# Wider value matmuls, padded cross queries, and a query spread issued by another engine, in a fused attention, Mamba and cross-attention kernel

**Trace summary.** The page is one execution under the profiler, slowest core; times in us unless marked ns, Lnnn a source line. Parts: engine busy times, 40 slices in busy tenths (PEclk is TensorE's granted clock), DMA queues, the critical chain, the costliest instruction groups (busy, mean ns, idle before and its releaser), DMA issues.

```text
span 1589.0 us, 26010 instructions
## 1 busy us (share of the span) xinstructions
PE 1416.8 (89%) x8392; PEld 1224.8 (77%) x8392; DVE 1170.2 (74%) x2161; ACT 1057.4 (67%) x2549; POOL 635.1 (40%) x514
## 2 busy tenths in 40 slices
PE   3667799999999999999999999999999999998776
PEld 2667687887878797888879797888879797877564
DVE  2847786959697886969597886959697887955531
ACT  2546657767686867768686867768686767763621
POOL 3446352535345352535345352535345352621000
PEclk8569889999999999999999999999999999999975
DMA  6001101110101000110101101110101101000000
GB/s 215 14 20 31 50 1 27 48 28 28 47 27 41 32 20 26 46 26 27 46 27 37 36 20 26 45 28 27 46 27 33 40 20 26 33 7 34 33 8 7
DMA packets 33065, 53.99 MB, mean 34 GB/s; under 512 B 5249, under 2 KB 23169, under 8 KB 30721
## 3 DMA queue, kind: packets, MB, share of 16 engines
q1 hardware_dynamic: 25216, 28.19, 5.6%
q10 hardware_dynamic: 7808, 25.30, 5.2%
HBM read 40.76 MB, written 4.33 MB: 28 GB/s over the span
## 4 chain that ended last, share of the span: by engine, by line
PE 62%; DVE 15%; ACT 10%; issue 7%; ACTq 3%; POOL 1%; DMA 1%; SPq 0%; DVEq 0%; POOLq 0%
PE mamba L1025 13%; PE ffn L1145 7%; PE ffn L1025 7%; PE scores L1096 5%; PE cross L1025 4%; PE attn_out L1115 4%; PE cross L1065 3%; PE mamba L1191 3%; PE turned L1058 3%; PE cross L1249 3%; ACTq L537 2%; DVE e L812 2%; ACT q L532 2%; PE cross L1058 2%; DVE xh L785 2%
## 5 line engine op out<-in xcount | busy, mean ns | idle before, releaser
L454 POOL TENSOR_TENSOR dec<-e,distg 128x512 f32<-128x512 f32 x128 | 166.9, 1304 | 444.1 <-DVE e L812 286.9
L443 POOL TENSOR_TENSOR dec<-dec,m 128x512 f32<-128x512 f32 x128 | 142.3, 1112 | 110.3 <-DVE m L827 110.3
L457 POOL TENSOR_TENSOR dec<-dec,rz 128x512 f32<-128x512 f32 x128 | 161.2, 1259 | 47.9 <-DVE rz L817 40.4
L899 DVE SCALAR_TENSOR_TENSOR acc<-mamba,convw,acc 128x254 f32<-128x254 f32 (+2 forms) x288 | 115.4, 469 | 87.5 <-ACT acc L615 87.5
L812 DVE TENSOR_TENSOR_SCAN e<-keep,e 128x516 f32<-128x516 f32 x128 | 168.3, 1315 | 0.1
L549 ACT ACTIVATE e<-scores,m 128x128 f32<-128x128 f32 x512 | 145.2, 373 | 18.5 <-DVE m L807 18.5
L1096 PEld LDWEIGHTS scores<-k,q0m 128*128 128x128 f32 x1024 | 142.5, 201 | 7.7 <-issue 0.6
L1115 PEld LDWEIGHTS attn_out<-v,e 128*128 128x128 f32 x1024 | 133.4, 199 | 16.9 <-issue 10.2
L1096 PE MATMUL scores<-k,q0m 128*128 128x128 f32 x1024 | 142.5, 285 | 0.0
L1025 PE MATMUL mamba<-xnT,win 128*128 128x256 f32 x384 | 115.2, 462 | 30.5 <-ACT xnT L601 30.0
L1115 PE MATMUL attn_out<-v,e 128*128 128x17 f32 x1024 | 132.4, 262 | 8.4 <-DVE att L835 3.9
(11 more groups left out here) (180 smaller groups left out, 3581.6 us busy)
## 6 DMA issues: line engine op xcount, KB each, us to landing
decay_all<-decay_d ACTq DMA_DIRECT2D x16, 1024.0 KB, 4.7
q0m<-q ACTq DMA_DIRECT2D x64, 128.0 KB, 2.4
xT<-in_xT SPq DMA_DIRECT2D x16, 256.0 KB, 2.6
cT<-in_cR SPq DMA_DIRECT2D x16, 256.0 KB, 2.9
xin<-in_x SPq DMA_DIRECT2D x16, 256.0 KB, 2.7
cTc<-in_cT SPq DMA_DIRECT2D x16, 256.0 KB, 2.6
out<-co SPq DMA_DIRECT2D x16, 256.0 KB, 2.2
win<-in_win SPq DMA_DIRECT2D x1, 1288.0 KB
```

Of the source, the lines that this page charges most:

```text
L443: V.tensor_tensor(out_, in_, m.unsqueeze(2).broadcast_to([P, 4, P]), ALU.subtract).then_inc(done.sem, 1)
L454: V.tensor_tensor(d, e0[:, u % 2, :, 0:P], heads(distg[:, u % 4, :]), ALU.mult).then_inc(distanced.sem, 1)
L457: V.tensor_tensor(d, d, rz[:, u % 2, :].unsqueeze(2).broadcast_to([P, 4, P]), ALU.mult).then_inc(normed.sem, 1)
L899: V.scalar_tensor_tensor(o, x_[:, :, 0:P - back], convw[:, m, k:k + 1], o, ALU.mult, ALU.add).then_inc(tap_done.sem, 1)
```

**Starting point.**

| what | before |
| --- | --- |
| time, median of 3 (lowest to highest) | 1583.86 us (1583.35 to 1585.25) |
| the profiled execution: its time / its span | 1590.81 us / 1589.0 us |
| TensorE busy, share of the span | 1416.8 us, 89% |
| VectorE busy | 1170.2 us, 74% |
| ScalarE busy | 1057.4 us, 67% |
| GpSimd busy | 635.1 us, 40% |
| granted TensorE clock, mean | 0.902 |
| chain that ended last: TensorE / VectorE / ScalarE / issue / ScalarE's queue | 62% / 15% / 10% / 7% / 3% |

**Task.**

```python
# block 0: attention with a distance decay, 16 heads of 16, then a feed-forward net
q, k, v = proj(query, Wk, bk), proj(key, Wk, bk), proj(values, Wv, bv)
scores = einsum('bhqd,bhkd->bhqk', q, k) / sqrt(dk)
p = softmax(where(allow, scores, NEG)) * allow
dist = sqrt(clip((p.sum(-1) - cumsum(p)) * abs(i - j), 0))
scores = scores * clip(exp(dist * -softplus(gammas)), 1e-5, 1e5)
out = einsum('bhqk,bhkd->bqhd', softmax(where(allow, scores, NEG)), v)
x = layer_norm(query + out @ Wo.T + bo)
x = layer_norm(x + relu(x @ W1.T + b1) @ W2.T + b2)

# block 1: a Mamba-2 block (scan over 128 tokens), then cross-attention, 8 heads of 32
h = x + rms(y * silu(z)) @ out_proj_w
q = (layer_norm(h, ca_ln_w, ca_ln_b) @ Wq)      # k = enc @ Wk, v = enc @ Wv
p = softmax(where(pad_mask, -1e9, q k^T / sqrt(32)))
out = h + (p v) @ Wo
```

**Modification.** Five things change. The value matmuls move the columns of several neighbouring heads at once (6 x 17 = 102 columns in place of 17 in the first block, 3 x 33 = 99 in place of 33 in the second); each leaves its own head's columns first, and the columns behind them are overwritten by the matmuls that follow. The cross queries stand in a tile of four zero-padded copies, so that the cross score matmuls take 128 rows and not 64; the layer norm's weight and bias are applied when the turned tokens leave PSUM, and no longer folded into `wq1` and a query bias. The transfers of the query spread are issued by SyncE instead of ScalarE, but for the first pair. `xh3` shares the memory of `co` and `res`. Nearly all positions in `AT` are set anew.

```diff
-    "qp": 1, "q": 0, "kp": 2, "k": 1, "vp": 28, "v": 30, "score": 5, "max1": 7, "take": 12, "exp1": 11, "scan": 14,
+    "qp": 1, "q": 2, "kp": 2, "k": 1, "vp": 21, "v": 29, "score": 5, "max1": 6, "take": 12, "exp1": 9, "scan": 14,
...
-        v0 = sb("v0", [P, PAIR, H0, DH0 + 1])
+        v0 = sb("v0", [P, PAIR, H0 + WIDE0 - 1, DH0 + 1])
...
-        q1 = sb("q1", [P, KC, 2, T2])
+        q1 = sb("q1", [P, KC, 4, T2])
...
+        def spread_q(queue, p):
+            queue.wait_ge(q_ready.sem, q_ready.at(p, 1))
+            for j in range(4):
+                queue.dma_start(q0m[32 * j:32 * (j + 1), :, 2 * j:2 * j + 2, :],
+                                q0[32 * j:32 * (j + 1), :, :, :]).then_inc(q_spread.sem, 16)
...
                 eng.wait_ge(v_proj.sem, v_proj.at(i - 1, 1))
                 load_a(i)
+                spread_q(eng, i)
                 load_c(i - 2, False)
                 load_x(i, False)
                 store(i - LAGS)
...
-                    act.wait_ge(q_ready.sem, q_ready.at(p, 1))
-                    for j in range(4):
-                        act.dma_start(q0m[32 * j:32 * (j + 1), :, 2 * j:2 * j + 2, :],
-                                      q0[32 * j:32 * (j + 1), :, :, :]).then_inc(q_spread.sem, 16)
+                    if isinstance(p, int) and p == 0:
+                        spread_q(act, p)
...
-                    S.activation(flat(xh3T), cross[:], ACT.Copy).then_inc(xh3T_ready.sem, 1)
+                    for c in range(KC):
+                        last = S.activation(xh3T[:, c, :], cross[:, c * T2:(c + 1) * T2], ACT.Identity,
+                                            bias=lb_c[:, c:c + 1], scale=lw_c[:, c:c + 1])
+                    last.then_inc(xh3T_ready.sem, 1)
...
-                    for c in range(KC):
-                        for par in range(2):
-                            last = S.activation(q1[:, c, par, :], cross[:, c * T2:(c + 1) * T2], ACT.Identity,
-                                                bias=qb1[:, c, par:par + 1], scale=half32[:, par:par + 1])
+                    for n_ in range(4):
+                        rows_ = slice(DH1 * n_, DH1 * (n_ + 1))
+                        last = S.activation(q1[rows_, :, n_, :], cross[rows_, :].rearrange("q (c t) -> q c t", c=KC),
+                                            ACT.Copy, scale=1.0 / math.sqrt(DH1))
...
-                        last = M.matmul(attn_out[:, hd * (DH0 + 1):(hd + 1) * (DH0 + 1)],
-                                        e1[:, u % 2, n_ * P:(n_ + 1) * P], v0[:, b, hd, :], start=True, stop=True)
+                        at_ = hd * (DH0 + 1) + (n_ // 2) * GAP0
+                        last = M.matmul(attn_out[:, at_:at_ + WIDE0 * (DH0 + 1)], e1[:, u % 2, n_ * P:(n_ + 1) * P],
+                                        v0[:, b, hd:hd + WIDE0, :].rearrange("q n d -> q (n d)"), start=True, stop=True)
...
-                    score(cross, q1, k1, 64 * (v % 2), 64, v // 2, first=False).then_inc(scored3.sem, 1)
+                    b, jj = divmod(v, 2)
+                    for n_ in range(4):
+                        last = M.matmul(cross[:, n_ * P:(n_ + 1) * P],
+                                        q1[:, n_ // 2, 2 * jj + n_ % 2, b * P:(b + 1) * P],
+                                        k1[:, n_ // 2, b * P:(b + 1) * P], start=False, stop=n_ == 3)
+                    last.then_inc(scored3.sem, 1)
...
-                        last = M.matmul(cross[:, n_ * (DH1 + 1):(n_ + 1) * (DH1 + 1)],
-                                        e3[:, 0, n_ * P:(n_ + 1) * P], v1[:, b, hd, :], start=True, stop=True)
+                        last = M.matmul(cross[:, n_ * (DH1 + 1):(n_ + WIDE1) * (DH1 + 1)], e3[:, 0, n_ * P:(n_ + 1) * P],
+                                        v1[:, b, hd:hd + WIDE1, :].rearrange("q n d -> q (n d)"), start=True, stop=True)
```

More of the change, by code:

```diff
@@ L19 @@
+import math
 from contextlib import ExitStack
@@ L46 @@
 H1, DH1 = 8, 32
+WIDE0, WIDE1 = 6, 3
+GAP0 = (WIDE0 - 1) * (DH0 + 1)
 EPS = 1e-5
@@ L59 @@
 AT = {
-    "qp": 1, "q": 0, "kp": 2, "k": 1, "vp": 28, "v": 30, "score": 5, "max1": 7, "take": 12, "exp1": 11, "scan": 14,
-    "recip": 16, "dist": 14, "log": 20, "root": 20, "eff": 21, "dec": 23, "max2": 24, "less2": 22, "turn": 27,
[5 rows of a table removed]
-    "dt_raw": 149, "dt_pos": 155, "dt_abs": 149, "dt_exp": 150, "dt_log": 153, "sp": 156, "decay": 157,
[9 rows of a table removed]
-    "co": 208, "t_co": 236, "coT": 235, "wo1": 241, "res": 242,
+    "qp": 1, "q": 2, "kp": 2, "k": 1, "vp": 21, "v": 29, "score": 5, "max1": 6, "take": 12, "exp1": 9, "scan": 14,
+    "recip": 17, "dist": 10, "log": 19, "root": 20, "eff": 21, "dec": 23, "max2": 23, "less2": 16, "turn": 27,
[5 rows of a table added]
+    "dt_raw": 143, "dt_pos": 147, "dt_abs": 144, "dt_exp": 145, "dt_log": 148, "sp": 150, "decay": 150,
[9 rows of a table added]
+    "co": 208, "t_co": 238, "coT": 237, "wo1": 241, "res": 247,
 }
@@ L118, in build @@
         half16 = sb("half16", [P, 2])
-        half32 = sb("half32", [P, 2])
         wk0 = sb("wk0", [P, KC, D])
@@ L133, in build @@
         qb0 = sb("qb0", [P, KC, 2])
-        qb1 = sb("qb1", [P, KC, 2])
         b1 = sb("b1", [P, FM])
@@ L217, in build @@
         cTc = sb("cTc", [P, KC, T2])
-        xh3 = sb("xh3", [P, PAIR, D])
         k1 = sb("k1", [P, KC, T2])
-        v1 = sb("v1", [P, PAIR, H1, DH1 + 1])
+        v1 = sb("v1", [P, PAIR, H1 + WIDE1 - 1, DH1 + 1])
         st3 = sb("st3", [P, PAIR, 6])
@@ L231, in build @@
         co = sb("co", [P, PAIR, D])
-        res = co
+        res = xh3 = co
         scores = [bank("scores0"), bank("scores1")]
@@ L353, in build @@
             (dtb[:], a["dt_bias"]), (nega[:], a["A_log"]), (eye4[:], a["eye4"]), (dskip_r[:], rows(a["D_skip"], HM)),
-            (mask8[:], rows(a["mask"], P)), (half32[:], a["half32"]),
+            (mask8[:], rows(a["mask"], P)),
             (lw_c[:], a["ca_ln_w"]), (lb_c[:], a["ca_ln_b"]), (wq1[:], a["wq1"]),
@@ L416, in _ @@
             V = nc.gpsimd
+            V.memset(q1[:].rearrange("q c n t -> q (c n t)"), 0.0)
             V.memset(q0m[:].rearrange("q c n t -> q (c n t)"), 0.0)
@@ L674, in cross_ @@
                     act.wait_ge(v1_proj.sem, v1_proj.at(p, 1))
-                    S.activation(v1[:, :, :, 0:DH1], cross[:].rearrange("q (b n d) -> q b n d", b=PAIR, d=DH1),
+                    S.activation(v1[:, :, 0:H1, 0:DH1], cross[:].rearrange("q (b n d) -> q b n d", b=PAIR, d=DH1),
                                  ACT.Copy).then_inc(v1_ready.sem, 1)
@@ L760, in set_up_normed @@
                     set_up_biases()
-                step(V.tensor_scalar(wq1[:, c, :], wq1[:, c, :], lw_c[:, c:c + 1], None, ALU.mult))
                 step(V.tensor_scalar(raw_w1[c], raw_w1[c], ln1w_c[:, c:c + 1], None, ALU.mult))
@@ L767, in set_up_biases @@
                 dve.wait_ge(set_up.sem, n[0])
-                for c in range(KC):
-                    for par in range(2):
-                        step(V.tensor_tensor(qb1[:, c, par:par + 1], cross[:, c:c + 1], half32[:, par:par + 1], ALU.mult))
                 step(V.tensor_tensor(b1[:], b1[:], cross[:, KC:KC + FM], ALU.add))
@@ L799, in attention @@
                     dve.wait_ge(v_proj.sem, v_proj.at(p, 1))
-                    V.tensor_tensor(v0[:, :, :, 0:DH0], attn_out[:].rearrange("q (b n d) -> q b n d", b=PAIR, d=DH0),
+                    V.tensor_tensor(v0[:, :, 0:H0, 0:DH0], attn_out[:].rearrange("q (b n d) -> q b n d", b=PAIR, d=DH0),
                                     bv_r[:].rearrange("q (n d) -> q n d", d=DH0).unsqueeze(1).broadcast_to([P, PAIR, H0, DH0]),
@@ L829, in attention @@
                     if at(t, f"out{b}"):
-                        o = attn_out[:, 0:H0 * (DH0 + 1)].rearrange("q (n d) -> q n d", d=DH0 + 1)
+                        o = attn_out[:, 0:H0 * (DH0 + 1) + 2 * GAP0].rearrange("q (c x) -> q c x", c=KC)[
+                            :, :, 0:8 * (DH0 + 1)].rearrange("q c (n d) -> q c n d", d=DH0 + 1)
                         dve.wait_ge(weighed.sem, weighed.at(p, 4 * b + 4))
-                        V.reciprocal(rz2[:], o[:, :, DH0]).then_inc(recip2.sem, 1)
+                        V.reciprocal(rz2[:].rearrange("q (c n) -> q c n", c=KC), o[:, :, :, DH0]).then_inc(recip2.sem, 1)
                         dve.wait_ge(recip2.sem, recip2.at(p, b + 1))
                         dve.wait_ge(att_turned.sem, att_turned.at(p - 1, 1))
-                        V.tensor_tensor(att[:, b, :].rearrange("q (n d) -> q n d", d=DH0), o[:, :, 0:DH0],
-                                        rz2[:].unsqueeze(2).broadcast_to([P, H0, DH0]), ALU.mult).then_inc(att_ready.sem, 1)
+                        V.tensor_tensor(att[:, b, :].rearrange("q (c n d) -> q c n d", c=KC, d=DH0), o[:, :, :, 0:DH0],
+                                        rz2[:].rearrange("q (c n) -> q c n", c=KC).unsqueeze(3)
+                                        .broadcast_to([P, KC, 8, DH0]), ALU.mult).then_inc(att_ready.sem, 1)
             def ffn_(t, p):
```

(11 more changed lines are left out.)

**Effect.** Run time went down by 4.8%.

| what | after |
| --- | --- |
| time, median of 4 (lowest to highest) | 1507.68 us (1505.97 to 1514.69) |
| the kernel before beside it, median of 4 | 1584.55 us (1583.35 to 1586.03) |
| ratio after to before, 95% interval | 0.9523 (0.9492 to 0.9554) |
| span of the profiled execution | 1505.8 us |
| TensorE busy | 1333.1 us, 89% |

The change took away 77 us, two and a half times the 30 us forecast. TensorE is busy for the same share of a shorter span, its mean clock has risen from 0.902 to 0.953, and the chain that ended last now runs through VectorE more than through TensorE.

What follows compares the result with a forecast made beforehand. TensorE, busy 759 of 800 us, was taken to set the pace. The terms 18 + 10 - 3 + 5 - 4 + 4 = 30 us gained gave 1554 us, range 1524 to 1584.

Steps and rivals of the forecast that it cites:

- TensorE sets the pace: Steady stretch: TensorE, busy 759 of 800 us at clock 0.94, sets the time; idle time on other engines is worth nothing.
- The spread: Query transfers issued by SyncE: 2.6 us a pair leave ScalarE (16 pairs: 42 us), counted as 18 us gained.
- the bound: Moving the query transfers off ScalarE can return at most TensorE's 30.0 us idle on the eviction before the mamba products.
- The discount: Other ScalarE work stands between the query transfers and the awaited eviction, so 18 us were counted, not 30.0 us.
- the 12 us of TensorE's waiting for the landed spread: TensorE's 12.0 us idle until the spread queries land would stay, since SyncE issues the same four transfers.
- The padded cross scores: Queries padded to 128 rows save 0.20 us in each of 64 units, 13 us; 10 us counted as gained.
- The wide value matmuls: Value matmuls of 102 columns fit nearly under the weight load that sets their time; 3 us lost.
- the clock that they might lift: Denser TensorE work may lift the granted clock above 0.94, though no row shows it; 5 us gained.
- The new positions: New positions of the steps in the iteration, counted with less set-up work: 4 us gained together, a guess.
- the shorter set-up: Less set-up work, counted together with the changed positions in the table: 4 us gained, a guess.
- The larger evictions of ScalarE: Cross queries leave PSUM in four 512-element pieces, normed tokens in two, in a waiting chain; 4 us lost.
- The way to a slower time that was named: SyncE starts the spread 1.5 us late per pair (24 us), value matmuls cost 17 us, ScalarE's freed time returns nothing: 1612 us.

**Why the prediction was wrong.**

The direction was right and the size was not: 30 us were forecast, with 1524 us as the lowest likely time, and 77 us came.

The main cause is one wait. In the kernel before ScalarE evicted the queries of one pair and issued the four transfers that spread them, 4.4 us in all, directly ahead of the eviction of `xnT`, for which TensorE's mamba products of another pair stood. TensorE idled there for 30 us in all, about 2.0 us each time, and in ten of eleven steady iterations its clock fell to 1.2 GHz at this wait, so that the sixteen records of the products took 5.40 to 6.76 us where they take 3.69 us at 2.4 GHz. With the spread given to SyncE and nothing else changed, the wait fell to 1.9 us and the time from 1586.42 to 1535.59 us: 51 of the 77 us. With only the new positions, which put `xnT` ahead of the query eviction, the wait fell to 0.7 us and the time to 1544.03 us.

Point by point:

- That TensorE sets the pace, and that only its own work and its idle time count, held for the kernel before. It left out the clock, which was in the row that the step rested on: 0.94 over 800 us is 48 us at stake.
- The spread was counted at 18 us, bounded by the 30 us of idle time. This is the step that failed: the bound left out the fall of the clock behind the idle time. Over eleven iterations the SyncE spread alone gave 25.6 us of idle time and 20.5 us of clock. The discount, that other work of ScalarE stands between transfers and eviction, was wrong as well: in the chain of the kernel before nothing but issue time stands there, and the wait went almost entirely.
- That the 12 us of TensorE's waiting for the landed spread would stay was about right: 11.5 us with the SyncE spread alone. In the kernel after, with the query eviction later, it is 19.3 us.
- The padded cross scores were counted at 10 us. With 64-row scores put back alone, the kernel after took 12.7 us more by the medians (1520.35 against 1507.68 us, measured at different times; the ratios are 0.9617 and 0.9523) and 5.2 us more of span in the profiled execution. The term is of the right order.
- The wide value matmuls were counted at 3 us lost and the clock that they might lift at 5 us gained. Both were too small. Put back to 17 and 33 columns in the kernel after, these matmuls were busy for 207.3 us in place of 219.0 us, so width costs some 12 us of busy time. And it lifts the clock far more than was counted: added alone to the kernel before, it brought the eleven iterations from 0.94 to 0.98, 36 us of clock. But only 10 us of time came of it, since idle time rose from 51.4 to 66.8 us, with TensorE waiting longer for VectorE, and its own work grew. In the full change, taking the wide matmuls out costs 18 us (1525.87 against 1507.68 us).
- The new positions were counted, with the shorter set-up, at 4 us, a guess. The guess missed what the table of positions shows: the query eviction goes from position 0 to position 2 of an iteration and so behind `xnT`, which stands at 1. Alone the new positions gave 42 us, and they remove the same wait as the spread's move does, so the two gains do not add: both together, without the denser matmuls, took 1533.51 us. Undoing the spread's move or the positions in the full change does not bring the wait back (0.7 us in both) and costs only 13 or 22 us. The positions have a second use: with the old ones the full change took 1530.17 us, though the clock stood at 0.99 over its eleven steady iterations. The set-up was not measured apart.
- The larger evictions of ScalarE, counted at 4 us lost, were not run by themselves. Their rows grew from 40.4 to 53.8 us of ScalarE's busy time. With both denser matmuls undone but new positions, SyncE spread and these evictions kept, the kernel took 1533.51 us, not measurably other than with the SyncE spread alone.
- The way to a slower time that was named, SyncE starting the spread 1.5 us late in each pair, did not come about: in the kernel after it issued the first transfer 0.03 us after the query eviction in each of its fifteen pairs.

So about two thirds of the gain are the wait and the clock behind it, and one third is the denser matmuls and the new positions together; of the 22 us of span that the denser matmuls give in the full change, 14 us lie in the start and the end and not in the steady iterations. Which of the many moved positions lets the higher clock count has not been tried.

**What to carry to other kernels.**

Price an idle stretch of TensorE together with the granted clock behind it: the wait here was 30 us in its row, and removing it gave 51 us. Where an engine's queue holds transfers ahead of an eviction, look at which step stands in front of which; moving the transfers to an idle queue and moving the eviction ahead of them did the same here (51 and 42 us), and together they gave 52 us. A higher clock shortens the time only as far as the other engines keep up: read the idle time beside the clock before counting it, and read the start and the end apart from the steady iterations.

**What was not expected of the hardware.**

The clock fell at quite short waits. In the kernel before, TensorE waited from 693.8 to 695.8 us, and the clock fell 1.3 us into that wait (1.00 until 695.1 us, 0.50 in the 6.8 us that follow). One iteration later it waited from 784.6 to 786.6 us, and the clock fell at 787.3 us, 0.7 us after the wait. It also fell behind 4.0 us in which TensorE was idle for only 0.26 us (the clock had been low before, from 732.7 to 736.1 us); it ran scores, cross scores of 64 rows, value matmuls of 17 columns and mamba products of 64 columns there. Windows of the kernel before:

```profile
738.90:742.90 4.00, 3.74 (x31) 3.39 (x30) 4.00 (x6) 2.13 (x6) 3.92 (x4) 1.00 0.00 0
742.90:746.30 3.40, 3.40 (x18) 3.40 (x18) 3.40 (x5) 2.32 (x7) 0.39 (x1) 0.50 0.00 0
```

Moving 102 and 99 columns where 17 and 33 are wanted raised the mean clock of the span from about 0.906 to about 0.94, though it only adds work. The wait ahead of the mamba products stayed at 28.1 us in that run, and yet the clock fell at it in five of the eleven iterations, not in ten: the wait alone does not decide. The rows of the cross scores had no such effect in the steady iterations: with 64 rows put back into the kernel after, the clock cost 3.4 us over the eleven, with 128 rows 5.1 us.

Only two levels were granted, 1.2 and 2.4 GHz: the clock records of all ten traces hold 0.50 and 1.00 and nothing else, and the values between in the rows are means. The Trainium skill says so as well ("TensorE: Matmul & The Clock Gate", section "What's actually happening"). The Trainium skill also says there that activity of the engine is what lifts the clock. The wide value matmuls agree with that in direction: more columns, and a higher clock.
